# A macaron block with RWKV attention: the middle normalisation is divided between VectorE and ScalarE

## The diff under test

VectorE normalises the first two tiles of a batch as before, h2 = (x2 - mean) * rstd. ScalarE does the other two as rstd * x2 + shift, in a new step `norm_mid` ahead of each `turned_mid` in its list. VectorE also writes the negated means, and GpSimd forms shift = -mean * rstd behind its power. TensorE's `turn_mid` waits for both halves, and the buffers' reuse for the new readers. JD is J // 2 = 2.

```diff
--- before.py
+++ after.py
@@ -231,6 +231,8 @@
         c_mv = two("c_mv", [P, J, 2])
         c_veps = two("c_veps", [P, J])
         c_rstd = two("c_rstd", [P, J])
+        c_neg = two("c_neg", [P, J])
+        c_shift = two("c_shift", [P, J])
         h2T = two_in(rows_row, 2 * T, T + 1)
         mix_k = two_in_room(8)
         mix_r = two_in_room(9)
@@ -294,7 +296,7 @@
         ATT = ["a_stats", "a_mv", "a_veps", "a_rstd", "a_own", "a_shift", "a_norm", "h1Tp", "h1T", "k", "v", "r", "th_r", "peak",
                "d_now", "d_out", "d_old", "d_neg", "d_pos", "e2b", "e1b", "e2", "e1", "kv", "aa", "bb",
                "num_new", "num_old", "den_old", "den", "num", "rden", "wkv", "rw", "wo", "x2", "c_stats",
-               "c_mv", "c_veps", "c_rstd", "h2", "h2Tp", "h2T", "dh", "mix_k", "mix_r", "cwk", "pos_kk",
+               "c_mv", "c_veps", "c_rstd", "c_shift", "h2", "h2_act", "h2Tp", "h2T", "dh", "mix_k", "mix_r", "cwk", "pos_kk",
                "kk", "a_in", "rr", "th_rr", "cwv", "x12", "rcv", "x_att"]
         sa = {n: sem("s_" + n + "_a") for n in ATT}
         s_edge = sem("s_edge")
@@ -462,8 +464,12 @@
                     g.wait_ge(sa["c_veps"], n)
                     if b >= 2:
                         g.wait_ge(sa["h2"], b - 1)
+                        g.wait_ge(sa["h2_act"], b - 1)
                     g.tensor_tensor(c_rstd[i][:, :], c_veps[i][:, :], half_neg[:, 0:J], ALU.pow
                                     ).then_inc(sa["c_rstd"], 1)
+                    g.wait_ge(sa["c_rstd"], n)
+                    g.tensor_tensor(c_shift[i][:, :], c_neg[i][:, :], c_rstd[i][:, :], ALU.mult
+                                    ).then_inc(sa["c_shift"], 1)
 
                 def fall(b):
                     i, n = b % 2, b + 1
@@ -668,6 +674,16 @@
                                  scale=vec["ln1_g"][:, 0:1], bias=vec["ln1_b"][:, 0:1]
                                  ).then_inc(sa["h1T"], 1)
 
+                def norm_mid(b):
+                    i, n = b % 2, b + 1
+                    a.wait_ge(sa["c_shift"], n)
+                    if b >= 2:
+                        a.wait_ge(sa["h2Tp"], b - 1)
+                    for j in range(JD, J):
+                        m = a.activation(h2[i][:, j, :], x2[i][:, j, :], ACT.Identity,
+                                         scale=c_rstd[i][:, j:j + 1], bias=c_shift[i][:, j:j + 1])
+                    m.then_inc(sa["h2_act"], 1)
+
                 def turned_mid(b):
                     i, n = b % 2, b + 1
                     a.wait_ge(sa["h2Tp"], n)
@@ -769,6 +785,7 @@
                 two_sides(2)
                 exp_old_out(2)
                 exp_now(2)
+                norm_mid(0)
                 turned_mid(0)
                 exp_new_out(2)
                 exp_old(2)
@@ -777,6 +794,7 @@
                 first_relus(0)
                 exp_now(3)
                 two_sides(3)
+                norm_mid(1)
                 turned_mid(1)
                 last_relus(0)
                 gate(0)
@@ -787,12 +805,14 @@
                 last_relus(1)
                 receptance(3)
                 gate(1)
+                norm_mid(2)
                 turned_mid(2)
                 block_input(3)
                 first_relus(2)
                 last_relus(2)
                 normalize(1, 0)
                 gate(2)
+                norm_mid(3)
                 turned_mid(3)
                 turned(1, 0)
                 first_relus(3)
@@ -1078,6 +1098,7 @@
                     d.wait_ge(sa["wo"], n)
                     d.wait_ge(sa["a_in"], n)
                     wait("x12", b - 1)
+                    wait("h2_act", b - 1)
                     d.scalar_tensor_tensor(out=x2[i][:, :, :].rearrange("p t d -> p (t d)"),
                                            in0=bank[4][:, :], scalar=0.5,
                                            in1=a_in[i][:, :, :].rearrange("p t d -> p (t d)"),
@@ -1091,8 +1112,9 @@
                         m = d.bn_aggr(c_mv[i][:, j, :], c_stats[i][:, j, :])
                     m.then_inc(sa["c_mv"], 1)
                     d.wait_ge(sa["c_mv"], n)
-                    wait("c_rstd", b - 1)
-                    d.tensor_scalar(c_veps[i][:, :], c_mv[i][:, :, 1], EPS, None, ALU.add
+                    wait("c_shift", b - 1)
+                    d.tensor_scalar(c_veps[i][:, :], c_mv[i][:, :, 1], EPS, None, ALU.add)
+                    d.tensor_scalar(c_neg[i][:, :], c_mv[i][:, :, 0], -1.0, None, ALU.mult
                                     ).then_inc(sa["c_veps"], 1)
 
                 def norm_in(b):
@@ -1108,7 +1130,7 @@
                     i, n = b % 2, b + 1
                     d.wait_ge(sa["c_rstd"], n)
                     wait("h2Tp", b - 1)
-                    for j in range(J):
+                    for j in range(JD):
                         m = d.tensor_scalar(h2[i][:, j, :], x2[i][:, j, :], c_mv[i][:, j, 0:1],
                                             c_rstd[i][:, j:j + 1], ALU.subtract, ALU.mult)
                     m.then_inc(sa["h2"], 1)
@@ -1531,6 +1553,7 @@
 
                 def turn_mid(b):
                     t.wait_ge(sa["h2"], b + 1)
+                    t.wait_ge(sa["h2_act"], b + 1)
                     wait("h1T", min(b + 3, NB))
                     wait("h2T", b)
                     turn_rows(b, h2, "h2Tp")
```

## The program it belongs to

```python
def _L0_attn_ref(x, ...):                      # x: [4, 512, 128], already normalised once
    h = layer_norm(x, ln1_g, ln1_b)
    hx = token_shift(h)                        # the previous token's row
    k = (h * tm_mix_k + hx * (1.0 - tm_mix_k)) @ wk
    v = (h * tm_mix_v + hx * (1.0 - tm_mix_v)) @ wv
    r = sigmoid((h * tm_mix_r + hx * (1.0 - tm_mix_r)) @ wr)
    wkv = wkv_scan(k, v, time_decay, time_first)
    x = x + (r * wkv) @ wo
    h = layer_norm(x, ln2_g, ln2_b)            # the middle normalisation
    hx = token_shift(h)
    kk = square(relu((h * cm_mix_k + hx * (1.0 - cm_mix_k)) @ cwk))
    rr = sigmoid((h * cm_mix_r + hx * (1.0 - cm_mix_r)) @ cwr)
    return x + rr * (kk @ cwv)

x = x + 0.5 * ffn(layernorm(x))                # mixture of experts, top 1 of 16, and a shared expert
x = x + _L0_attn_ref(layernorm(x), ...)
x = x + 0.5 * ffn(layernorm(x))
```

## Where the time went without the edit

| | |
|---|---|
| median of 3 runs | 299.76 us (299.73 to 301.92) |
| the profiled execution's own time | 298.94 us |
| its span | 297.2 us |
| TensorE busy | 231.5 us, 78% |
| VectorE busy | 192.6 us, 65% |
| GpSimd busy | 150.6 us, 51% |
| ScalarE busy | 125.9 us, 42% |
| chain that ended last | TensorE 41%, VectorE 20%, GpSimd 13%, issue 12%, DMA 11%, ScalarE 0% |

### Profiler output for the unedited kernel

The page is one execution under the profiler, slowest core; times in us unless marked ns, Lnnn a source line. Parts: engine busy times, 40 slices in busy tenths (PEclk is TensorE's granted clock), DMA queues, the critical chain, the costliest instruction groups (busy, mean ns, idle before and its releaser), DMA issues.

```text
span 297.2 us, 4978 instructions
## 1 busy us (share of the span) xinstructions
PE 231.5 (78%) x1468; PEld 181.4 (61%) x1468; DVE 192.6 (65%) x590; ACT 125.9 (42%) x305; POOL 150.6 (51%) x182
## 2 busy tenths in 40 slices
PE   4799784999999027746878979799988499999920
PEld 4657553999999012313434746667854399999910
DVE  5938952444444279999999999795896244444403
ACT  2466310444444211940368376568731034444410
POOL 5506760366666346545846364511777017666640
PEclk9999998999999758987779999999999989999995
DMA  6995166996111320000000000000015699511127
GB/s 217 412 402 197 55 202 221 288 385 265 46 44 53 93 77 0 0 0 1 0 0 3 0 0 0 2 0 3 28 56 159 233 288 361 203 46 44 53 55 266
DMA packets 17674, 35.36 MB, mean 119 GB/s; under 512 B 2960, under 2 KB 7056, under 8 KB 17520
## 3 DMA queue, kind: packets, MB, share of 16 engines
q1 hardware_dynamic: 14640, 28.82, 28.0%
q0 software_dynamic: 3008, 6.23, 6.2%
HBM read 26.68 MB, written 8.36 MB: 118 GB/s over the span
## 4 chain that ended last, share of the span: by engine, by line
PE 41%; DVE 20%; POOL 13%; issue 12%; DMA 11%; SPq 1%; POOLq 0%; ACT 0%; DVEq 0%
PE bank L1485 19%; POOL xs_dram L422 9%; PE bank L1494 9%; DMA xs_dram<-xs,slot 3%; PE bank L1585 2%; PE bank L1475 2%; DMA y_rows<-y_dram 2%; DMA x_rows<-xs_dram 2%; DMA X<-in_x_dram 2%; DVE xnT L1112 2%; PE bank L1447 2%; DMA y_dram<-y_rows,out_row 1%; DVE aa L1177 1%; DVE xn L1103 1%; DVE rest_w L1198 1%
## 5 line engine op out<-in xcount | busy, mean ns | idle before, releaser
L436 POOL DMA_INDIRECT y_dram<-y_rows,out_row x62 | 59.4, 957 | 53.7 <-ACT y_rows L645 52.5
L1014 DVE TENSOR_TENSOR ma<-mg,bank 128x256 f32<-128x256 f32 x62 | 26.1, 422 | 48.8 <-ACT mg L636 38.6
L636 ACT ACTIVATE mg<-bank 128x256 f32<-128x256 f32 x62 | 23.8, 383 | 61.8 <-PE bank L1485 61.8
L422 POOL DMA_INDIRECT xs_dram<-xs,slot x32 | 31.1, 973 | 19.0 <-DVE slot L916 10.0
L1485 PE MATMUL bank<-xsT,experts 128*128 128x128 f32 x256 | 36.1, 288 | 0.0
L1485 PEld LDWEIGHTS bank<-xsT,experts 128*128 128x128 f32 x256 | 33.8, 206 | 0.0
L1485 PE MATMUL bank<-xsT,rest_w 128*128 128x128 f32 x240 | 31.7, 275 | 0.0
L1485 PEld LDWEIGHTS bank<-xsT,rest_w 128*128 128x128 f32 x240 | 29.2, 192 | 0.0
L1475 PE MATMUL bank<-ident,x_rows 128*128 128x128 f32 x62 | 17.5, 288 | 7.3 <-DMA x_rows<-xs_dram 7.3
L1008 DVE COPY xsT<-bank 128x128 f32<-128x128 f32 x62 | 17.5, 285 | 6.9 <-PE bank L1475 6.9
L628 ACT ACTIVATE sg<-bank 128x512 f32<-128x512 f32 x16 | 9.5, 595 | 27.5 <-PE bank L1448 27.5
(11 more groups left out here) (186 smaller groups left out, 487.3 us busy)
## 6 DMA issues: line engine op xcount, KB each, us to landing
rest_w<-in_experts_dram SPq DMA_DIRECT2D x30, 384.0 KB, 4.9
experts<-in_experts_dram SPq DMA_DIRECT2D x4, 1536.0 KB, 15.8
y_rows<-y_dram SPq DMA_DIRECT2D x8, 256.0 KB, 3.7
x_rows<-xs_dram SPq DMA_DIRECT2D x30, 66.0 KB, 3.9
x_rows<-xs_dram SPq DMA_DIRECT2D x4, 330.0 KB, 3.7
xs_dram<-x_rows SPq DMA_DIRECT2D x1, 1056.0 KB, 7.6
X<-in_x_dram SPq DMA_DIRECT2D x4, 256.0 KB, 5.2
out_dram<-X SPq DMA_DIRECT2D x4, 256.0 KB, 2.5
```

The source lines that it names most:

```text
L422: g.indirect_dma_start(out=xs_dram, out_offset=bass.IndirectOffsetOnAxis(ap=slot[:, k:k + 1], axis=0), in_=xs[:, k, :], in_offset=None).th ...
L436: g.indirect_dma_start(out=y_dram, out_offset=bass.IndirectOffsetOnAxis(ap=out_row[:, n:n + 1], axis=0), in_=y_rows[:, n % NROW, :], in_of ...
L636: a.activation(mg[n % NMG][:, :], bank[2 + n % NGU][:, 0:F2 // 2], ACT.Silu).then_inc(s_mg, 1)
L1014: d.tensor_tensor(ma[n % NMG][:, :, :].rearrange("p c f -> p (c f)"), mg[n % NMG][:, :], bank[2 + n % NGU][:, F2 // 2:F2], ALU.mult).then_ ...
```

## Forecast, written ahead of the run

No single engine was taken as the limit in the RWKV stage, but a chain of waits through VectorE, GpSimd and TensorE; 2.3 + 0.7 + 0.4 = 3.4 us later, predicted 303.0 us, range 300.3 to 305.3.

## On the chip

Run time went up by 2.5%.

The changed kernel takes 309.37 us (median of 4 runs, 305.64 to 311.06), the kernel before 300.28 us: a ratio of 1.0252, 95% interval 1.0147 to 1.0356. Run again on another occasion it took 306.57 us for 300.68 us, a ratio of 1.0239 (1.0144 to 1.0333). So it is about 2.4% slower, some 7 us.

The account below looks back on a forecast made before the run.

Parts of the forecast that it names:

- Batch 0: Transposes wait for ScalarE's half behind the third batch's exponentials; VectorE's residual of batch 1 2.7 us late, counted as 2.3 us.
- Batch 3: ScalarE's half follows the gate's tanh and ends near 189.96; transposes, started at 189.31 before, 0.7 us late on the chain.
- Batch 2, Batch 1: Middle normalisation: ScalarE late by about a microsecond, VectorE early by 0.56 us; 0.2 us net loss, an estimate.
- The multiply on GpSimd: New small multiply ahead of ScalarE's half, counted at nothing: in batch 3 its input is there before ScalarE is free.
- The way to the other side: VectorE's idle places between scans absorb the late projection, its spared 4 x 0.56 us come through: near 299.0 us; over 1% faster 0.04.

## Looking back

### Why the prediction was wrong

The main cause is the place of ScalarE's half in ScalarE's list. ScalarE works in order, TensorE works in order, and the changed transposes wait for both halves; so ScalarE's unrelated work ahead of its half delays all of TensorE's work behind the transposes. With only ScalarE's four halves moved ahead in its list, the sharing, the bias and all the waits kept, the kernel took 301.08 us for 300.37 before, ratio 1.0017 (0.9975 to 1.0059); as changed it took 306.57 to 309.37 us, ratio 1.024 to 1.025. The Trainium skill says of such queues, in "PSUM — Partial Sum Buffer", section "Engine vs sequencer instructions", that those of ScalarE, VectorE and GpSimd are strictly first in, first out, and that matmuls complete in program order; the trace agrees, with TensorE idle for 3.86 us while the projection behind the transposes waited.

The direction and the mechanism were forecast, slower by a wait at batch 0. The sum was not: 3.4 us were forecast, 303.0 us in a range to 305.3 (3.4 us on 299.76 would be 303.2), and the RWKV stage lost 7.6 us in one pair of traces (113.47 for 105.91) and 7.5 in another (114.35 for 106.90). In what follows the stage is cut at VectorE's steps, its normalisation of batch 0 and its residuals of batches 1, 2 and 3 (the additions of the projection to the block's input), and a batch's loss is what the stretch with its normalisation grew by; a granted clock of 1.00 is TensorE's full speed. In the first pair the miss of 4.2 us is 1.3 us at batch 0, 1.5 at batch 1, 1.2 at batch 2 and 0.2 ahead of them: the steps that failed are the prices of these three batches, the clock in two of them counted at nothing.

- **Batch 0, forecast at 2.3 us, measured at 3.6 and 4.5 us.** The forecast had ScalarE's half behind the third batch's exponentials, as it was. It put the transposes and the projection behind that half at the durations that they had before, 0.60 and 1.16 us. TensorE had by then been idle for nearly 3.9 us, and the rows show them at 1.09 and 1.92 us, at granted clock 0.50: 1.25 us more in the two durations, about 1.0 us more from the half's end to VectorE's residual (2.94 us, for 1.9 in the forecast). The forecast's residual was 2.7 us late; it counted 2.3, as the key product of batch 3 would come only about 2 us late. That product began 2.9 us late, and with batch 0 alone shared the later stretches gave nothing back (0.05 to 0.10 us over the first trace of before). With ScalarE's half of batch 0 alone moved ahead, the stretch was 4.33 us for 4.84 before, at clock 1.00. The products ahead of the transposes ran at full speed in that trace too, but so they did in a kernel with the half in its late place and 14 unused transposes ahead of batch 0's, which still lost 2.6 us there. The 0.9 us between the two traces of the change came from the receptance product that ScalarE's list waits for ahead of its half: it ended 2.7 us behind VectorE's start at batch 0 in one, 1.8 us in the other, at clocks of about 0.7. In a second trace of the old kernel it was as late; batch 0's stretch stayed at 4.85 us, and the next one grew from 21.94 to 22.81 us. The Trainium skill, "TensorE: Matmul & The Clock Gate", section "What's actually happening", has the clock at one of two rates, 1.2 or 2.4 GHz, the lower one being the default that activity releases; the 0.50 and 1.00 of these stretches agree.
- **Batch 3, forecast at 0.7 us, measured at 0.65 us.** The step was right: ScalarE's half came behind the gate's tanh, and with the halves moved ahead this stretch was 25.88 us, 0.11 over before.
- **Batch 2, forecast at 0.2 us, measured at 1.38 us.** The forecast set VectorE's 0.56 us against ScalarE's lateness. But TensorE starts when the later half is there, so the earlier one earns nothing: VectorE was done at 184.5, ScalarE at 186.5. TensorE reached the next projection late, and VectorE waited for it. With all halves moved ahead this stretch was 13.63 us for 14.49 in the change and 13.11 before; even there ScalarE's half ended 1.0 us behind VectorE's (177.36 for 176.36).
- **Batch 1, forecast at 0.2 us, measured at 1.7 us in both traces of the change, over the first trace of before; 0.8 us over the second, whose stretch was 22.81 us.** The place counts here too: TensorE was idle for 0.94 and 0.98 us ahead of these transposes, and moving batch 1's half ahead as well as batch 0's took the stretch from 22.89 to 21.99 us. The clock counts beside it: 32 products of batch 0's channel output took 5.3 us for 3.7, in part at clock 0.58. The two make more than 1.7 us because before there was slack at the end of the stretch: VectorE came to the residual 0.7 us after the projection's end (171.24 for 170.50). Why the clock fell there in two traces and not in others is open: the wait ahead of these products was 1.98 to 2.00 us in the two traces of the change and in three others, of kernels with a half moved or with the 14 transposes, where the clock stayed up.
- **The multiply on GpSimd, counted at nothing.** Right: with only batch 0 shared and the bias formed in all four, the later batches lost 0.05 to 0.10 us each against the first trace of before.
- **The way to the other side, that VectorE's spared 4 x 0.56 us come through.** They didn't, even with every half moved ahead: batch 0's stretch was 0.51 us shorter (4.33 for 4.84), and the whole stage 106.26 us for 105.91 and 106.90. Later stretches gave it back: 13.63 us for 13.11, 25.88 for 25.77.

About the 1.8 us ahead of the stage and 1.9 us behind it in the first trace: the start of the stage lay between 99.7 and 106.0 us in eight traces whose code ahead of it is the same, 106.0 and 99.7 of them in the changed kernel itself, so the first is scatter. From the first scatter to the end the two traces of before took 87.1 and 88.1 us, the two of the change 88.9 and 89.5: the second is open.

### What to carry to other kernels

Work that moves to a less busy engine takes a place in that engine's list: look up what stands ahead of it there, and start it where its inputs are ready, not where its result is used (at batch 0 the bias was there at 143.8 and ScalarE began at 152.0). When two engines each make half of what a third waits for, only the later half counts. A wait of several microseconds in TensorE's list should be priced with the products behind it at either clock (behind 3.9 us of it they ran at 0.50 here), and a change of some microseconds is better judged by the stretch of its own stage than by the whole time.

### What was not expected of the hardware

The same code, up to the start of the RWKV stage, took 99.7 to 106.0 us in eight traces, while pieces of the stage without a clock change repeated within 0.1 us (14.49, 14.50 and 14.49 us at batch 2; 26.42 us from batch 3's residual on in four traces). Fourteen transposes of the identity, 1.69 us of work ahead of 3.30 us of idle time, did not keep the clock up: the projection behind them took 1.91 us, as without them. And the same idle time can go either way: behind 2.75 us of it, batch 2's transposes took 0.63 us in both traces of the change and 1.09 us in the kernel with the 14 transposes.
